# New orders of the steps in a decoder layer's block-product units, with product 3 directly behind product 5

### What is the reference?

```python
# x, ctx: 16 x 64 x 512; E = 512; 32 query heads, 8 key/value heads, head dimension 128
x = x + layernorm(x) @ (block-masked weight).T + bias
h = layernorm(x)
q = rope(h @ Wq)           # 32 heads
k = rope(ctx @ Wk)         # 8 heads, each shared by 4 query heads
v = ctx @ Wv
x = x + softmax(mask(q @ k.T / sqrt(128))) @ v @ Wo
x = x + gated_experts(layernorm(x))     # 4 experts of rank 16, the best 2
```

### Which lines change?

TensorE makes product 3 ahead of product 1. ScalarE swaps the halves of its sums around the transfer of the maxima. VectorE's list has the cosine products and the sums of the next unit between the softmax steps. The x sums of the first block unit are prepared earlier, with one more buffer (X1_F32), from K stores that are issued within the set-up loop. GpSimd's list for the entry into the block units is reordered, with the odd unit of the first pass taken out of the loop.

```diff
 # TensorE, even_unit
                     multiply(5, j, RING[j], last=False)
+                weights_of(3, g + 1)
+                for j in range(2):
+                    pe.wait_ge(t1_added, t1_count(5, g + 1, j))
+                    multiply(3, j, RING[j], first=False)
                 if not last:
                     weights_of(1, g + 2)
                     pe.wait_ge(o_lo, 4 * u - 2)
                     for j in range(2):
                         multiply(1, j, RING[2 + j], last=False)
-                weights_of(3, g + 1)
-                for j in range(2):
-                    pe.wait_ge(t1_added, t1_count(5, g + 1, j))
-                    multiply(3, j, RING[j], first=False)
 # SyncE, set-up
+            keep_k(0, d_kept[0])
             with sp.Fori(1, PAIRS - 1) as p:
...
                 store_v(p + 1, 1)
+                keep_k(p, d_kept[0])
             sp.wait_ge(tr_filled, TR_SETUP + 4 * (PAIRS - 1) + 2)
             load_wq(0)
...
             load_v(0, True)
-            for p in range(PAIRS - 1):
-                keep_k(p, d_kept[p // 2])
 # ScalarE, even_unit
+                swap_c12(g + 1, 0)
                 move_max(2 * g + 2)
+                swap_c12(g + 1, 1)
                 exponentials(2 * g + 2)
-                swap_c12(g + 1, 0)
-                swap_c12(g + 1, 1)
                 move_sum(2 * g + 2)
 # ScalarE, entry: round_x(7, ...) now within unit 2
-            round_x(7, X7_F32, x_summed, 3)
             round_x(6, X6_F32, x_summed, 4)
-            act.wait_ge(qk_filled, QK_Q + 2 * GROUP * FIRST_FAST)
             round_x(5, X5_F32, x_summed, 2)
+            keep_m1(FIRST_FAST, 0)
+            keep_m1(FIRST_FAST, 1)
             round_weight(7, FIRST_FAST)
             round_weight(6, FIRST_FAST)
-            keep_m1(FIRST_FAST, 0)
-            keep_m1(FIRST_FAST, 1)
 # VectorE, odd_unit
-                for j in range(2):
-                    sum_cos(u + 1, j, 0, q_rot[0][:, :, j, :])
                 output_lo(u - 1, 0)
                 for j in range(2):
                     turn_scores(u, j)
+                sum_cos(u + 1, 0, 0, q_rot[0][:, :, 0, :])
                 for j in range(2):
                     cap_scores(u, 1, j)
+                sum_cos(u + 1, 1, 0, q_rot[0][:, :, 1, :])
 # VectorE, even_unit
                 for j in range(2):
                     turn_scores(u, j)
+                sum_cos(u + 1, 0, 1, q_rot[1][:, :, 2, :])
                 for j in range(2):
                     cap_scores(u, 0, j)
+                sum_cos(u + 1, 1, 1, q_rot[1][:, :, 3, :])
+                sum_add(u + 1, 0, 1, 2)
                 add_c12(g + 1, 0)
+                sum_add(u + 1, 1, 1, 3)
                 for j in range(2):
                     find_max(u, j)
                 add_c12(g + 1, 1)
-                for j in range(2):
-                    sum_cos(u + 1, j, 1, q_rot[1][:, :, 2 + j, :])
-                join_max(u)
                 if not last:
                     add_c11(g + 2, 0)
+                join_max(u)
                 shift(u, 0)
                 shift(u, 1)
+                sum_cos(u + 1, 2, 1, q_rot[1][:, :, 0, :])
                 if not last:
                     add_c11(g + 2, 1)
-                for j in range(2):
-                    sum_add(u + 1, j, 1, 2 + j)
                 find_sum(u, 0)
                 find_sum(u, 1)
-                sum_cos(u + 1, 2, 1, q_rot[1][:, :, 0, :])
+                sum_cos(u + 1, 3, 1, q_rot[1][:, :, 1, :])
+                sum_add(u + 1, 2, 1, 0)
                 join_sum(u)
-                sum_cos(u + 1, 3, 1, q_rot[1][:, :, 1, :])
-                for j in range(2):
-                    sum_add(u + 1, 2 + j, 1, j)
+                sum_add(u + 1, 3, 1, 1)
                 add_output(u - 1, 1, 0, RING[0])
 # VectorE, units 1 and 2: sum_x_first now in unit 1, sum_x_second in its place in unit 2
-                if u == 2:
+                if u == 1:
                     sum_x_first()
+                else:
+                    sum_x_second()
 # GpSimd, entry
+            pool.wait_ge(d_kept[0], 48)
+            pool.wait_ge(tr_dve, TR_SETUP + 8)
+            join_x(1, X1_F32)
+            join_x(2, X4_F32)
             split_wq(0)
...
             normalise(2, 0)
             normalise(2, 1)
+            split_x(7, X7_F32)
             q_sin(3, 1, 3)
             for i in (1, 2, 4):
                 split_weight(i, FIRST_FAST)
             sum_weights(FIRST_FAST)
-            split_x(7, X7_F32)
+            split_weight(7, FIRST_FAST)
+            split_weight(6, FIRST_FAST)
             split_x(6, X6_F32)
             split_x(5, X5_F32)
-            split_weight(7, FIRST_FAST)
-            split_weight(6, FIRST_FAST)
             split_x(4, X4_F32)
-            split_weight(5, FIRST_FAST)
-            split_weight(3, FIRST_FAST)
 # GpSimd, first odd unit
+            split_wo(g)
             q_sin(u + 1, 0, 0)
             q_sin(u + 1, 0, 1)
-            split_wo(g)
+            split_weight(5, g + 1)
+            split_weight(3, g + 1)
             q_sin(u + 1, 0, 2)
             q_sin(u + 1, 0, 3)
```

More of the change, by code:

```diff
@@ L221, in decoder_layer @@
         X4_F32, X5_F32 = pair(k_rot[:, 4, :]), pair(k_rot[:, 3, :])
+        X1_F32 = pair(k_rot[:, 5, :])
         X6_F32, X7_F32 = pair(late_f32[:, 4 * BANK:6 * BANK]), pair(late_f32[:, 8 * BANK:10 * BANK])
@@ L456, in keep_k @@
                 sp.wait_ge(rotated, QK_K + 4 * p + 4)
-                sp.dma_start(k_dram[2 * p:2 * p + 2].rearrange("g p k -> p g k"), k_rot[:, 2 * p:2 * p + 2, :]).then_inc(done, 16)
+                sp.dma_start(k_dram[bass.ds(2 * p, 2)].rearrange("g p k -> p g k"),
+                             k_rot[:, bass.ds(2 * p, 2), :]).then_inc(done, 16)
+            keep_k(0, d_kept[0])
             with sp.Fori(1, PAIRS - 1) as p:
@@ L517, in _ @@
             for n in range(2):
-                sp.wait_ge(d_kept[n], 32)
+                sp.wait_ge(d_kept[n], (48, 16)[n])
             move_k(1)
@@ L1155, in unit @@
                 swap_q(u + 1, 1 - t, 2)
+                if u == 2:
+                    round_x(7, X7_F32, x_summed, 3)
                 swap_q(u + 1, 1 - t, 3)
@@ L1189, in round_weight @@
                         for n in range(2):
-                            act.wait_ge(d_kept[n], 32)
+                            act.wait_ge(d_kept[n], (48, 16)[n])
                 else:
@@ L1640, in q_add @@
                 if isinstance(u, int) and u == 1 and h == 0:
-                    dve.wait_ge(d_kept[0], 32)
+                    dve.wait_ge(d_kept[0], 48)
                 tt(q_rot[t][:, :, h, :], by_batch(cos_part[:, b, :]), by_batch(swapped[:, b, :]), ALU.add).then_inc(rotated, 1)
@@ L1679, in sum_x_first @@
                 sum_x(0, X7_F32, X7_F32, X5_F32, ALU.subtract)
-                sum_x(1, X5_F32, X5_F32, X6_F32, ALU.subtract)
+                sum_x(1, X5_F32, X5_F32, X1_F32, ALU.subtract)
             def sum_x_second():
-                sum_x(2, X6_F32, X7_F32, X6_F32, ALU.add)
+                sum_x(2, X6_F32, X7_F32, X1_F32, ALU.add)
                 sum_x(3, X4_F32, X4_F32, X6_F32, ALU.subtract)
@@ L1805, in unit @@
                 q_cos(u + 1, 1 - t, 3)
-                if u == 2:
-                    sum_x_second()
                 add_output(u - 1, 1 - t, 0, ring(t, 0))
@@ L2031, in normalise @@
                                    ALU.mult).then_inc(probs_ready, 1)
[L2033 to L2037, removed]
             def unit(u, t):
@@ L2071, in split_weight, with odd_unit @@
                 lo_part(W_OF[i][1], RAW_OF[i], W_OF[i][0]).then_inc(w_ready, 1)
-            def odd_unit(g, last=False):
+            def odd_unit(g, first=False, last=False):
                 u = 2 * g + 1
+                if first:
+                    split_wo(g)
                 q_sin(u + 1, 0, 0)
                 q_sin(u + 1, 0, 1)
-                split_wo(g)
+                if not first:
+                    split_wo(g)
+                else:
+                    split_weight(5, g + 1)
+                    split_weight(3, g + 1)
                 q_sin(u + 1, 0, 2)
@@ L2105, in _ @@
                 q_sin(0, 0, h)
-            first_unit()
+            q_sin(1, 1, 0)
             pool.wait_ge(tr_dve, TR_SETUP + 4 * PAIRS)
             pool.wait_ge(wo_filled, TILES)
-            join_x(1, X6_F32)
             join_x(3, X7_F32)
+            q_sin(1, 1, 1)
+            q_sin(1, 1, 2)
+            join_x(None, X5_F32)
+            q_sin(1, 1, 3)
+            normalise(0, 0)
+            normalise(0, 1)
             split_wq(1)
@@ L2113, in _ @@
             unit(1, 1)
[L2114 to L2117, removed]
             q_sin(3, 1, 0)
@@ L2126, in _ @@
             sum_weights(FIRST_FAST)
-            split_x(7, X7_F32)
+            split_weight(7, FIRST_FAST)
+            split_weight(6, FIRST_FAST)
             split_x(6, X6_F32)
             split_x(5, X5_F32)
-            split_weight(7, FIRST_FAST)
-            split_weight(6, FIRST_FAST)
```

(6 more changed lines are left out.)

### What does the profiler show before the change?

How to read it: one execution, slowest core, us unless ns; L and a number is a source line. 1 busy time by engine, 2 the same in 40 slices (tenths; PEclk the granted TensorE clock), 3 DMA queues, 4 the chain that set the end, 5 groups by cost and what they waited for, 6 DMA issues and landing times.

```text
span 626.0 us, 9035 instructions
## 1 busy us (share of the span) xinstructions
PE 567.2 (91%) x2906; PEld 457.0 (73%) x2906; DVE 496.7 (79%) x805; ACT 298.7 (48%) x603; POOL 337.7 (54%) x256
## 2 busy tenths in 40 slices
PE   5999999999979949799799799989989989995995
PEld 5988898887858736678587577857868767773884
DVE  5687585778868881969987996998899699697975
ACT  4443243445742453746454573554557456361502
POOL 0254414134497279874865868486495857235023
PEclk9999999999979979899899999989999998997999
DMA  9851212284141000410211040021103001100003
GB/s 306 280 129 30 89 40 95 73 280 169 35 138 64 34 1 0 135 68 1 101 67 34 0 167 34 0 101 67 34 22 146 34 0 59 53 25 1 2 1 135
DMA packets 30034, 47.67 MB, mean 76 GB/s; under 512 B 5876, under 2 KB 14324, under 8 KB 30008
## 3 DMA queue, kind: packets, MB, share of 16 engines
q1 hardware_dynamic: 30008, 47.34, 22.9%
HBM read 36.85 MB, written 10.49 MB: 76 GB/s over the span
## 4 chain that ended last, share of the span: by engine, by line
PE 60%; DVE 18%; issue 9%; POOL 7%; ACT 4%; DMA 1%; DVEq 1%; SPq 0%; ACTq 0%; POOLq 0%
PE bank L540 16%; PE bank L542 15%; PE bank L541 15%; PE bank L738 5%; PE bank L755 5%; DVE rope_tmp L1358 4%; DVE k_rot L1358 3%; ACT rope_tmp L976 2%; POOL wide_lo L1964 2%; DVE xacc L1358 2%; PE bank L546 2%; DVE turned L1358 1%; PE bank L920 1%; DVE half_max L1589 1%; POOL rope_tmp L2024 1%
## 5 line engine op out<-in xcount | busy, mean ns | idle before, releaser
L2024 POOL TENSOR_TENSOR rope_tmp<-rope_tmp,sinT 128x512 f32<-128x512 f32 x64 | 87.9, 1377 | 125.4 <-ACT rope_tmp L976 125.2
L540 PE MATMUL bank<-wide_hi,mid_hi 128*128 128x512 f32 x320 | 125.4, 392 | 2.5 <-DVE k_rot L1358 1.3
L542 PE MATMUL bank<-wide_hi,mid_lo 128*128 128x512 f32 x320 | 124.7, 390 | 0.0
L541 PE MATMUL bank<-wide_lo,mid_hi 128*128 128x512 f32 x320 | 124.6, 389 | 0.0
L1964 POOL TENSOR_TENSOR wide_lo<-raw,wide_hi 128x512 fp32r<-128x512 f32 x64 | 87.0, 1378 | 22.0 <-ACT wide_hi L976 21.4
L976 ACT ACTIVATE rope_tmp<-bank 64x512 f32<-64x512 f32 x88 | 52.1, 592 | 64.6 <-PE bank L542 50.6
L976 ACT ACTIVATE mid_hi<-bank 128x512 fp32r<-128x512 f32 x64 | 33.2, 602 | 91.0 <-PE bank L755 91.0
L540 PEld LDWEIGHTS bank<-wide_hi,mid_hi 128*128 128x128 f32 x320 | 60.1, 188 | 16.6 <-issue 2.2
L542 PEld LDWEIGHTS bank<-wide_hi,mid_lo 128*128 128x128 f32 x320 | 60.1, 188 | 12.7
L541 PEld LDWEIGHTS bank<-wide_lo,mid_hi 128*128 128x128 f32 x320 | 60.1, 188 | 12.4
L540 PE MATMUL bank<-xnT_hi,wide_hi 128*128 128x512 f32 x136 | 56.3, 414 | 12.1 <-POOL wide_lo L1964 12.1
(11 more groups left out here) (164 smaller groups left out, 1280.5 us busy)
## 6 DMA issues: line engine op xcount, KB each, us to landing
raw<-in_L_xattn_Wq SPq DMA_DIRECT2D x8, 1024.0 KB, 5.6
raw<-in_L_xattn_Wo SPq DMA_DIRECT2D x16, 512.0 KB, 4.1
v_now<-v_scratch SPq DMA_DIRECT2D x8, 512.0 KB, 3.4
k_scratch<-k_rot SPq DMA_DIRECT2D x4, 1024.0 KB, 7.0
v_scratch<-turned SPq DMA_DIRECT2D x14, 256.0 KB, 2.3
k_rot<-k_scratch SPq DMA_DIRECT2D x7, 512.0 KB, 5.1
raw<-in_ctx SPq DMA_DIRECT2D x8, 256.0 KB, 4.6
q_mem<-in_L_xattn_Wv SPq DMA_DIRECT2D x4, 512.0 KB, 5.2
```

The source lines that it names most:

```text
L540: pe.matmul(dst, lhs[0], rhs[0], start=first, stop=False, skip_group_check=goes_on)
L541: pe.matmul(dst, lhs[0], rhs[1], start=False, stop=False, skip_group_check=goes_on)
L542: return pe.matmul(dst, lhs[1], rhs[0], start=False, stop=last, skip_group_check=goes_on)
L2024: pool.tensor_tensor(swapped[:, b, :], swapped[:, b, :], sinT[:, t * UTOK:(t + 1) * UTOK], ALU.mult).then_inc(rope_sin, 1)
```

### How fast was the old version?

| | before |
|---|---|
| median of three runs | 627.83 us (627.66 to 628.7) |
| profiled execution, its own time | 628.05 us |
| its span | 626.0 us |
| TensorE busy | 567.2 us (91%) |
| VectorE busy | 496.7 us (79%) |
| ScalarE busy | 298.7 us (48%) |
| GpSimd busy | 337.7 us (54%) |

### What was expected?

TensorE bounds, busy 91% of the span; its waits can be won. Waits 11 us, slow score groups 2, entry 2, last even unit 2 make 17, less 2 for set-up: 628 - 15 is 613 us, range 604 to 624.

### Faster or slower?

Faster: a run takes 4.0% less time than it did.

The kernel takes 603.35 us after the change, median of four runs (600.8 to 605.32), against 628.17 (627.66 to 628.7) for the kernel before in the same runs: a ratio of 0.9602, with a 95% interval of 0.9565 to 0.964.

The account below looks back on a forecast made before the run.

Parts of the forecast that it names:

- What bounds: TensorE, busy 91% of the span; its waits on VectorE's xacc additions can be won, about 2 us of VectorE's list being contention.
- I expect about 2.2 us of each 3.1 to go, five times, 11 us: Repeated stretch, five TensorE waits before the scores on VectorE's xacc additions: about 2.2 us of each 3.1 goes, 11 us.
- 2 us more in the last even unit: Last even unit, same VectorE list ahead of the 7.2 us wait: 2 us won.
- 2 us from slow score groups: Score groups behind such a wait took 3.63 us, 1.95 without one: 2 us won.
- Set-up and entry, +2 and -2: Entry: GpSimd's reordered list wins net 2 us; set-up: K stores and joins before the first Wq load cost 2.
- Product 3 directly behind product 5: Even unit, TensorE: product 3 made directly behind product 5, part of the change expected to shorten waits before the scores; no separate size.
- The way to a slower kernel: K store ahead of Wq and joins delay first unit some 7 us, contention merely moves, waits stay: about 632 us; slower 0.12.

### Why was the prediction right in kind and too small?

The kernel became 25 us faster, from 628.17 to 603.35, because VectorE's list in the even unit of the block products became 2.7 us shorter without losing an instruction: 25.20 us before, 22.46 after, with busy time down by 2.52. There are six such even units. Its instructions with two SBUF operands had run beside GpSimd and been held up there; with the new lists ScalarE gives GpSimd its input some 3 us earlier, and the late sums run while GpSimd pauses. TensorE had waited for this list at the odd scores, 3.1 us each time; the waits are now 0.2. With only the even lists of VectorE and ScalarE changed, the kernel before took 600.38 us, so these two carry the whole gain. With the weight rests and normalising products that GpSimd makes beside the old lists cut to an eighth, and no list reordered, it took 608.92, and the waits fell from 3.1 to 0.7, with VectorE's busy time in the list down by 2.43 and its idle time unchanged: it is the contention that made the list long.

The Trainium skill states this rule: in "SBUF — State Buffer", section "Who interferes with whom", a VectorE instruction with two SBUF inputs contends with a GpSimd instruction that reads SBUF, and one with at most one SBUF input, outside the modes that use both ports, does not. By that rule the trace agrees: beside GpSimd two sums from SBUF took 3.23 us and 1.28 without it, and three additions with an operand in PSUM took 1.87 beside it.

Point by point (an even half runs from the even unit's scores to the next odd scores, an odd half from there to the next even scores, and the tail is what follows the last even unit):

- *What bounds.* The prediction took TensorE's waits on VectorE's additions as what can be won, and VectorE's list with about 2 us of contention as their cause. The waits and the cause held. The 2 us were the two late sums alone; against the same instructions without GpSimd the list held 4.0 us of contention.
- *"I expect about 2.2 us of each 3.1 to go, five times, 11 us", and 2 us more in the last even unit.* The term was too small. Five even halves got 2.75 us shorter each and the last one 2.9: 16.7 us against 13 forecast. Of the 4.0 us of contention some 2.5 went, since the sums now run in a gap of GpSimd's, and the idle time in the list fell a little too. In the last even unit the wait of 7.2 us is gone from in front of the V products, but most of it was not won: its output projection waits 3.1 us where it waited 1.3, and some 1.6 us go to slow passes behind that wait.
- *"2 us from slow score groups".* This is the step that failed most. It priced one row, a score group of 3.63 us against 1.95, as if it were about the only one. Four of the five waits in front of the odd scores were followed by scores and V products that took 1.6 us more together, at a mean granted clock of 0.70 over 5.6 us in place of 1.00 over 4.0, and the groups behind the 7.2 us wait took 2.3 more. That is 8.9 us of slow passes before (6.6 and 2.3), and after none in these places. The odd halves gave 5.4 of it, because the odd unit's new list costs about 0.2 us in each (23.41 against 23.20 us with the old one), and the tail gave 2.3: 7.7 us where 2 was forecast.
- *Set-up and entry, +2 and -2.* Their sum was right, 0 forecast and -0.13 measured, but by luck: the forecast had the gain come from a shorter wait of 8.6 us in front of the first block product, and it came from elsewhere. Up to the first odd scores the set-up cost 2.85 us (1.0 of it already at the first projections, 13.96 against 13.00 us from the start, ahead of all that was moved), and a wait of 3.5 us on weight parts behind them shrank to 0.2. The 8.6 us wait stayed (9.0); TensorE started the first block product 1.3 us earlier, but then waited 3.9 us for a copy by ScalarE, 2.3 before.
- *Product 3 directly behind product 5.* It was taken as part of what frees the lists. It is not: with it undone the kernel took 601.45 us against 603.35, no difference clear of the intervals. VectorE comes to the sum that takes product 3 late enough for either order. In the trace it costs 0.45 us in each even half, as ScalarE gets product 1 later and moves the maxima behind its copies.
- *The way to a slower kernel* (K stores ahead of the Wq load, contention only moved) did not come about: set-up lost 2.85 us, not 7. That the orders depend on each other was seen all the same: the rest of the change with the old two lists took 635.0 us, more than the kernel before.

In sum, the range was missed by under 1 us, less than the runs of the changed kernel differ among themselves (600.8 to 605.32), but the forecast itself by two terms: 3.7 us in the even halves and 5.7 in the slow passes are the 9 us by which the gain between the two traces (24.2) is above the 15 forecast.

What stays open: ScalarE's new order was not tried without VectorE's, so what it is worth alone is not known. The part of the 635.0 us that belongs to each of the changes left in was read from the trace, not tried one by one. With the two lists alone the kernel was measured at 600.38 us, 3 below the whole change, but the intervals of the two ratios overlap. Why one of the five waits of 3.1 us was followed by no slow pass was not found.

### What carries over to other kernels?

Where TensorE waits for a long list of VectorE's, look at the durations in the list before its length: where two-operand instructions are twice as long in one stretch as in another, see whether GpSimd runs beside them. If so, as here, moving them away, or giving GpSimd its input earlier so that it is done before, shortens the list without removing anything. A list is worth as much as the lists that feed it: VectorE's new order alone gave a quarter of the gain (6.7 us of some 27); ScalarE's had to change with it. And a wait that goes from one place can come back in another, as in the last even unit, so count the stretch and not the wait. Price a wait of TensorE with the rate behind it, over all its occurrences: here 3.1 us of waiting cost up to 4.8.

### What did the runs show of the hardware that had not been expected?

- The hold-up by GpSimd lasted to the end of a GpSimd instruction and did not scale with size. A sum of 128x32 elements took 0.18 us alone, 0.72 beside the sines before the change, and 1.28 beside a weight rest in the kernel with VectorE's list alone. Both times it ended within 0.05 us of the GpSimd instruction beside it (296.41 and 296.36, 351.39 and 351.34). The two late sums, 3.23 us, ran at the pace of the GpSimd instructions beside them (2.95 to 2.99 us for two), and GpSimd's own became longer by little (1.3 us alone, 1.5 beside them).
- TensorE's granted clock fell behind waits of 3.1 us, to a mean of 0.70 over the next 5.6 us, in four cases of five; the fifth, of the same length, was followed by 1.00. The wait of 3.1 us in the last even unit after the change was followed by 0.70 too. In the kernel with GpSimd's work cut the clock behind a wait of 0.69 us was 1.00.
